# Attention over a graph, one core: a semaphore per head for the stacked queries and keys, and a new table of which of a batch's 48 units carries which side work

## The chip, the cores and the metric

One core of a Trainium2 chip runs the whole program once. The metric is device time in microseconds from the first to the last instruction of the launch, as the median of several executions. TensorE is written PE below, its weight loads PEld, VectorE DVE, ScalarE ACT, GpSimd POOL, SyncE SP. SP issues all DMAs of this kernel.

## The reference, cut to what matters

```python
h = relu(layernorm(x))                       # x: 16 x 512 x 384
q, k, v = h @ Wq + bq, h @ Wk + bk, h @ Wv + bv   # 12 heads of 32
scores = q k^T / sqrt(32) + beta * adj       # per head, 512 x 512
scores = where(adj > 0, scores, -9e15)
x = x + softmax(scores) @ v                  # the attention layer, L0
h = relu(layernorm(x))
x = x + digcn(h, adj)                        # two graph-convolution layers, L1
```

The change touches the first layer alone. The second one is a separate stage behind it, and none of its instructions is added, removed or moved.

## The kernel before, in words

`attention_phase` runs its 16 batches one after the other. A batch is 48 **units**: 3 groups of 4 heads, for each group 4 blocks of 128 query rows, and in each block the 4 heads one by one (`unit(n)`: group n // 16, block n // 4 % 4, head 4 * group + n % 4). Unit n of a batch is, in this text, the stretch on PE from its scores matmul to that of unit n + 1, and S(n) is the time at which that matmul starts. In a unit PE computes the scores of one head and one block (L369, 128x512), four transposes of the softmax numerators of unit n - 3 (L380), and whatever side work the tables put there. DVE adds the mask and takes the row minimum ("shift", L616), ACT takes the exponential (L502), and the transposed block is copied out of PSUM by ACT (L495) or, for the units in `DVE_UNITS`, by DVE (L625). The scores go to two PSUM banks in turn, so S(n) waits for the shift of unit n - 2.

The side work of a batch is dealt over its units by hand-written tables:

- `QK_STEPS[t]`: six steps of three matmuls (L338) that project the queries and keys of group t. Groups 1 and 2 belong to the batch itself, group 0 to the next batch. ACT moves each finished half one unit later (`move_qk`, L475) and DVE splits off its low part two units later (`split_qk`, L556).
- `V_STEPS`: twelve steps of three matmuls (L345) for the next batch's values; DVE moves each finished quarter (`move_v`, L565).
- `OUT_STEPS`: the four transposes of the previous batch's output (L420), each scaled by DVE one unit later (L585). The four use one PSUM bank, so each waits for the scaling of the one before.
- `STATS_STEPS`, `AGGR_STEPS`, `Z_STEPS`: on DVE the layer-norm statistics (L530, L537) and the normalised rows (L542) of the next batch. `HT_STEPS`: their transposes on PE (L332).
- Every eighth unit (3, 11, 19, ...) PE also runs 64 small matmuls for the context (L396).

Each engine runs its own list strictly in the order in which the code writes it; on DVE the side work of a unit stands ahead of that unit's shift.

The projected group is rearranged by SP: `stack_group` (L221) waits for both splits of the group and then issues 16 DMAs, four for each head, that build `a_stack`. Before the change all 16 increase one semaphore of the group, and PE waits at the first unit of the group (0, 16, 32) until all 16 have landed. In SP's list stands, for a batch: the load of the next batch's x (L231), the stack of group 1, the stores of x1 (L241), loads of x and of the adjacency (L243, L247), the stack of group 2, the stack of the next batch's group 0; and then again the load of x for the batch after.

```python
if r == 0 and h % HG == 0:
    pe.wait_ge(stack_in[t], b * 16 * DMAS_PER_GROUP + 16 * DMAS_PER_GROUP)
if prev or n >= 2:
    pe.wait_ge(shifted, b * UN + n - 1)
```

## Time and profile before

| | |
|---|---|
| median of 3 runs | 2426.15 us (2425.77 to 2426.6) |
| the profiled execution | 2425.03 us, its span 2423.3 us |
| attention stage | from 38.0 us (first scores) to 1146.6 us (last output transpose) |
| one batch in the middle | about 68.4 us, S(0) to the next S(0) |
| PE, DVE, ACT, POOL busy | 97%, 76%, 58%, 38% of the span |
| granted TensorE clock | mean 0.991 |

The page's slices show PE at nine tenths or more from the second slice to the end, and the DMA engines at five to six tenths during the attention stage. The sections that follow are about the attention stage. "Idle before" in a row is time in which the engine did nothing ahead of that instruction, with what ended the wait behind the arrow; starts of consecutive instructions on one engine give the time that a piece of work takes in the stream.

### The profile page before, as it was taken

How to read it: one execution, taken by the hardware profiler on the slowest of the kernel's cores; microseconds unless marked ns; L12 is line 12 of the kernel's file. 1: busy time of each engine (PE TensorE's matmuls, PEld its weight loads, DVE VectorE, ACT ScalarE, POOL GpSimd, SP SyncE). 2: the span in 40 equal slices, each digit the busy share in tenths (PEclk: the TensorE clock that was granted, in tenths of full speed). 3: DMA queues.
4: the chain of work that ended last, by engine and by line, in shares of the span. 5: the costliest groups of instructions: out<-in, count | busy, mean ns of one | idle time of the engine just before them, and what ended most of it. 6: DMA issues, size and time to landing. Idle time of an engine off the chain costs nothing.

```text
span 2423.3 us, 59812 instructions
## 1 busy us (share of the span) xinstructions
PE 2343.9 (97%) x19446; PEld 2153.1 (89%) x19446; DVE 1833.5 (76%) x4567; ACT 1397.3 (58%) x3174; POOL 924.0 (38%) x957
## 2 busy tenths in 40 slices
PE   6999999999999999997999999999999999999998
PEld 5888888888888888885899999999999999999998
DVE  4777777777777777775768778788687786977867
ACT  3888888888888888886333343333333333333232
POOL 2223332133233331220344545454454545454544
PEclk8999999999999999998999999999999999999999
DMA  5466556555566556544301002010020100101000
GB/s 149 113 161 162 139 140 159 135 125 135 141 162 153 141 145 157 130 104 123 104 18 45 27 18 70 17 44 26 17 70 0 61 26 18 60 9 58 30 1 27
DMA packets 123598, 207.14 MB, mean 85 GB/s; under 512 B 18416, under 2 KB 63984, under 8 KB 123376
## 3 DMA queue, kind: packets, MB, share of 16 engines
q1 hardware_dynamic: 123376, 204.28, 32.2%
q8 instruction: 127, 2.08, 0.4%
q14 instruction: 95, 0.78, 0.1%
HBM read 78.39 MB, written 25.17 MB: 43 GB/s over the span
## 4 chain that ended last, share of the span: by engine, by line
PE 45%; DVE 3%; issue 3%; POOL 1%; ACT 0%; DVEq 0%; POOLq 0%; ACTq 0%
PE b_ps_rows L979 22%; PE b_ps_mixed L1012 11%; PE b_ps_u L966 8%; PE b_ps_t L996 2%; PE b_ps_t L952 1%; DVE b_z L1147 1%; PE b_ps_u L971 1%; POOL b_at_diag L882 1%; DVE b_h_lo L1153 1%; DVE b_bn_m L1225 0%; DVE b_mixed L1218 0%; POOL b_rows L896 0%; POOL b_rstd_x L860 0%; DVE b_at L1205 0%; ACT b_at L1090 0%
## 5 line engine op out<-in xcount | busy, mean ns | idle before, releaser
L502 ACT ACTIVATE a_probs<-a_probs,a_neg_max 128x512 f32<-128x512 f32 x768 | 555.0, 724 | 79.8 <-DVE a_neg_max L616 76.9
L380 PE MATMUL a_ps_probs_t<-a_ident,a_probs 128*128 128x128 f32 x3072 | 463.2, 273 | 4.7 <-ACT a_probs_t L495 3.9
L380 PEld LDWEIGHTS a_ps_probs_t<-a_ident,a_probs 128*128 128x128 f32 x3072 | 379.1, 141 | 80.3 <-ACT a_probs L502 6.8
L896 POOL TENSOR_TENSOR b_rows<-b_full,b_rows 128x384 fp32r<-128x384 f32 x256 | 278.4, 1087 | 351.8 <-ACT b_rows L1083 351.7
L979 PE MATMUL b_ps_rows<-b_w_hi,b_h_lo 128*128 128x384 f32 x1152 | 401.6, 349 | 0.0
L495 ACT ACTIVATE a_probs_t<-a_ps_probs_t 128x512 f32<-128x512 f32 x576 | 342.9, 595 | 87.9 <-PE a_ps_probs_t L380 85.4
L979 PE MATMUL b_ps_rows<-b_w_hi,b_h_hi 128*128 128x384 f32 x1152 | 387.6, 336 | 0.0
L979 PE MATMUL b_ps_rows<-b_w_lo,b_h_hi 128*128 128x384 f32 x1152 | 387.5, 336 | 0.0
L369 PE MATMUL a_ps_scores<-a_stack 128*128 128x512 f32 x768 | 341.0, 444 | 33.5 <-DMA a_stack<-a_qk_src 29.1
L616 DVE CUSTOM_DVE_ANT_0 a_probs<-a_ps_scores,a_neg_adj_odd 128x512 f32<-128x512 f32 x384 | 260.0, 685 | 104.6 <-PE a_ps_scores L369 97.8
L616 DVE CUSTOM_DVE_ANT_0 a_probs<-a_ps_scores,neg_adj_or_x 128x512 f32<-128x512 f32 x384 | 259.7, 684 | 90.7 <-PE a_ps_scores L369 88.2
L1083 ACT ACTIVATE b_rows<-b_full 128x384 fp32r<-128x384 f32 x256 | 134.2, 524 | 322.5 <-DVE b_full L1200 320.7
L319 POOL TENSOR_TENSOR a_x<-a_x,a_x_res 128x384 f32<-128x384 f32 x64 | 65.3, 1020 | 557.3 <-DVE a_x L585 557.3
L1012 PE MATMUL b_ps_mixed<-b_rows,b_at 128*128 128x384 f32 x1152 | 227.1, 340 | 0.2 <-DVE b_w_lo L1124 0.2
L979 PEld LDWEIGHTS b_ps_rows<-b_w_lo,b_h_hi 128*128 128x128 f32 x1152 | 217.1, 188 | 0.0
L979 PEld LDWEIGHTS b_ps_rows<-b_w_hi,b_h_lo 128*128 128x128 f32 x1152 | 216.7, 188 | 0.4 <-DVE b_full L1200 0.4
L979 PEld LDWEIGHTS b_ps_rows<-b_w_hi,b_h_hi 128*128 128x128 f32 x1152 | 216.4, 188 | 0.0
L369 PEld LDWEIGHTS a_ps_scores<-a_stack 128*128 128x128 f32 x768 | 145.5, 190 | 68.4 <-DVE a_neg_max L616 29.1
L889 POOL TENSOR_TENSOR b_rstd_m<-b_var_m,b_minus_half 128x1 f32<-128x1 f32 x128 | 99.3, 775 | 268.8 <-DVE b_var_m L1234 268.8
L1012 PEld LDWEIGHTS b_ps_mixed<-b_rows,b_at 128*128 128x128 f32 x1152 | 199.5, 188 | 0.5 <-DVE b_w_lo L1124 0.5
L882 POOL TENSOR_TENSOR b_at_diag<-b_at,b_masks 128x256 fp32r<-128x256 f32 x256 | 189.8, 762 | 9.6 <-DVE b_at L1205 8.2
L1200 DVE TENSOR_TENSOR b_full<-b_ps_rows,b_bias 128x384 f32<-128x384 f32 x256 | 141.8, 554 | 66.5 <-PE b_ps_rows L979 66.1
(139 smaller groups left out, 4823.2 us busy)
## 6 DMA issues: line engine op xcount, KB each, us to landing
a_stack<-a_qk_src SPq DMA_DIRECT2D x768, 128.0 KB, 2.6
adj_or_delta<-in_adj_dram SPq DMA_DIRECT2D x16, 1024.0 KB, 8.9
x_or_own<-in_x_dram SPq DMA_DIRECT2D x16, 768.0 KB, 4.5
a_x_res<-in_x_dram SPq DMA_DIRECT2D x16, 768.0 KB, 4.8
x_dram<-a_x SPq DMA_DIRECT2D x64, 192.0 KB, 2.0
out_dram<-z_or_y SPq DMA_DIRECT2D x64, 192.0 KB, 2.3
b_adj_even<-in_adj_dram SPq DMA_DIRECT2D x8, 1024.0 KB, 5.2
b_adj_odd<-in_adj_dram SPq DMA_DIRECT2D x8, 1024.0 KB, 7.6
```

Of the source, the lines that this page charges most:

```text
L369: nc.tensor.matmul(ps_scores[n % 2][:, :], stack[:, h, 0, cols(r)], stack[:, h, 1, :], start=True, stop=True).then_inc(scores_mm, 1)
L380: last = nc.tensor.transpose(ps_probs_t[u % 2][:, cols(k)], probs[:, u % 4, cols(k)], ident[:, :])
L495: act.activation(probs_t[:, u % RING, :, :], ps_probs_t[u % 2][:, :].rearrange("p (k q) -> p k q", k=R), ACT.Copy).then_inc(pt_by_act, 1)
L502: act.activation(probs[:, n % 4, :], probs[:, n % 4, :], ACT.Exp, scale=-1.0, bias=neg_max[:, n:n + 1], accum_out=row_sum[:, par, r, h:h + ...
L616: nc.vector.tensor_tensor_reduce(out=probs[:, n % 4, :], in0=ps_scores[n % 2][:, :], in1=neg_adj[par][:, r], scale=1.0, scalar=3.0e38, op0 ...
L882: last = pool.tensor_tensor(at_diag[:, r, side, :, :], at[:, r, :, r, :].bitcast(F32), masks[:, side, :].unsqueeze(1).to_broadcast([P, 2, ...
L896: pool.tensor_tensor(rows[:, m, 1, r, :], full[:, k % 4, :], rows[:, m, 0, r, :].bitcast(F32), ALU.subtract).then_inc(rows_lo, 1)
L966: last = nc.tensor.matmul(ps_u[r % 2][:, first:N], h_part[a][:, c, cols(r)], h_part[b][:, c, first:N], start=(c == 0 and n == 0), stop=(c ...
L979: last = nc.tensor.matmul(ps_rows[k % 2][:, 0:D], h_part[a][:, c, cols(r)], w_part[b][:, l, m, c, :], start=(c == 0 and n == 0), stop=(c = ...
L1012: last = nc.tensor.matmul(ps_mixed[r % 2][:, 0:D], weights[:, a, :], rows[:, side, b, k, :], start=(j == 0 and n == 0), stop=(j == len(blo ...
L1083: act.activation(rows[:, m, 0, r, :], full[:, k % 4, :], ACT.Copy).then_inc(rows_hi, 1)
L1200: nc.vector.tensor_tensor(to, ps_rows[k % 2][:, 0:D], bias[:, l, m, :], ALU.add).then_inc(full_ready, 1)
```

## The change

The semaphore of a group becomes four, one for each head. PE waits for a head's four DMAs at that head's first unit (0 to 3, 16 to 19, 32 to 35) where it waited for the whole group at the first. `move_qk` waits for all four heads where it waited for the group. The tables are dealt anew, and `DVE_UNITS` has 11 entries where it had 12, so that ACT copies 37 blocks of a batch and DVE 11.

```diff
--- before.py
+++ after.py
@@ -138,7 +138,7 @@
         z_ready, ht_mm = sem("a_z_ready"), sem("a_ht_mm")
         h_hi_ready, h_lo_ready = sem("a_h_hi_ready"), sem("a_h_lo_ready")
         qk_mm, qk_hi, qk_lo = sem("a_qk_mm"), sem("a_qk_hi"), sem("a_qk_lo")
-        stack_in = [sem(f"a_stack_in{t}") for t in range(G)]
+        stack_in = [[sem(f"a_stack_in{t}_{j}") for j in range(HG)] for t in range(G)]
         v_mm, v_ready = sem("a_v_mm"), sem("a_v_ready")
         scores_mm, shifted, exp_done = sem("a_scores_mm"), sem("a_shifted"), sem("a_exp_done")
         pt_mm, pt_by_act, pt_by_dve = sem("a_pt_mm"), sem("a_pt_by_act"), sem("a_pt_by_dve")
@@ -148,7 +148,7 @@
 
 
 
-        DVE_UNITS = [2, 17, 25, 27, 29, 32, 34, 36, 37, 39, 40, 46]
+        DVE_UNITS = [2, 11, 14, 17, 20, 22, 28, 29, 35, 41, 46]
 
         def by_dve(u):
             return u % UN in DVE_UNITS
@@ -166,17 +166,17 @@
 
             return u // (R * HG), u // HG % R, (u // (R * HG)) * HG + u % HG
 
-        DMAS_PER_GROUP = HG * len(STACKED)
-
-
-
-
-        QK_STEPS = {1: [0, 1, 2, 3, 4, 5], 2: [6, 8, 10, 11, 13, 14], 0: [19, 20, 21, 23, 28, 29]}
-        OUT_STEPS = [6, 8, 9, 10]
-        STATS_STEPS, AGGR_STEPS = [0, 0, 0, 3], [2, 8, 9, 10]
-        Z_STEPS = [12, 13, 14, 15]
-        HT_STEPS = [16, 17, 18]
-        V_STEPS = [21, 24, 26, 30, 31, 33, 37, 39, 40, 42, 45, 46]
+        PER_HEAD = 16 * len(STACKED)
+
+
+
+
+        QK_STEPS = {1: [0, 1, 2, 3, 4, 5], 2: [6, 7, 8, 9, 13, 14], 0: [20, 21, 26, 29, 31, 34]}
+        OUT_STEPS = [5, 6, 7, 8]
+        STATS_STEPS, AGGR_STEPS = [0, 2, 5, 8], [4, 8, 9, 9]
+        Z_STEPS = [11, 12, 12, 13]
+        HT_STEPS = [17, 18, 19]
+        V_STEPS = [22, 23, 24, 33, 34, 36, 38, 39, 41, 42, 44, 46]
         T_LAG, PV_LAG, PV_EVERY = 3, 11, 8
         RING = 12
 
@@ -221,7 +221,7 @@
                         sp.dma_start(
                             stack[cols(s, HD), t * HG + j, :, :].bitcast(F32),
                             qk_src[cols(j, HD), ring, q:k + 1:k - q, :].bitcast(F32),
-                        ).then_inc(stack_in[t], 16)
+                        ).then_inc(stack_in[t][j], 16)
 
             def body(b, par, prev, cur, nxt):
                 c = b + 1
@@ -362,8 +362,8 @@
                     if cur:
 
                         t, r, h = unit(n)
-                        if r == 0 and h % HG == 0:
-                            pe.wait_ge(stack_in[t], b * 16 * DMAS_PER_GROUP + 16 * DMAS_PER_GROUP)
+                        if r == 0:
+                            pe.wait_ge(stack_in[t][h % HG], b * PER_HEAD + PER_HEAD)
                         if prev or n >= 2:
                             pe.wait_ge(shifted, b * UN + n - 1)
                         nc.tensor.matmul(ps_scores[n % 2][:, :], stack[:, h, 0, cols(r)], stack[:, h, 1, :],
@@ -468,10 +468,11 @@
                 act.wait_ge(qk_mm, b * 2 * G + 2 * t + m + 1)
                 if m == 0:
 
-                    if t == 2:
-                        act.wait_ge(stack_in[0], b * 16 * DMAS_PER_GROUP + 16 * DMAS_PER_GROUP)
-                    elif prev:
-                        act.wait_ge(stack_in[t + 1], b * 16 * DMAS_PER_GROUP)
+                    for j in range(HG):
+                        if t == 2:
+                            act.wait_ge(stack_in[0][j], b * PER_HEAD + PER_HEAD)
+                        elif prev:
+                            act.wait_ge(stack_in[t + 1][j], b * PER_HEAD)
                 act.activation(qk_src[:, (par + t) % 2, 2 * m, :], ps_mm[m][:, :], ACT.Identity,
                                bias=bias_qk[:, m, t:t + 1]).then_inc(qk_hi, 1)
```

The order of the instructions shows it at three places. The first is PE in the looped body at units 16 and 17 (L369 scores, L380 transposes, L332 transposes of the next batch's rows), with the semaphores that each row waits for. Before:

```order
L368 REGISTER_ALU [waits a_stack_in1]
L369 MATMUL a_ps_scores<-a_stack 128x512 [waits a_shifted]
L378 REGISTER_ALU [waits a_exp_done]
L380 MATMUL a_ps_probs_t<-a_ident,a_probs 128x128 [waits a_pt_by_act]
L380 MATMUL a_ps_probs_t<-a_ident,a_probs 128x128 x3
L426 ISA
L427 ISA [waits a_z_ready]
L332 MATMUL a_ps_mm<-a_ident,z_or_y 128x128 [waits a_out_scaled,a_v_ready,a_qk_lo]
L332 MATMUL a_ps_mm<-a_ident,z_or_y 128x128 x3
```

Now:

```order
L368 REGISTER_ALU [waits a_stack_in1_0]
L369 MATMUL a_ps_scores<-a_stack 128x512 [waits a_shifted]
L376 REGISTER_ALU [waits a_exp_done]
L380 MATMUL a_ps_probs_t<-a_ident,a_probs 128x128 [waits a_pt_by_dve]
L380 MATMUL a_ps_probs_t<-a_ident,a_probs 128x128 x3
L368 REGISTER_ALU [waits a_stack_in1_1]
L369 MATMUL a_ps_scores<-a_stack 128x512 [waits a_shifted]
L378 REGISTER_ALU [waits a_exp_done]
L380 MATMUL a_ps_probs_t<-a_ident,a_probs 128x128 [waits a_pt_by_act]
L380 MATMUL a_ps_probs_t<-a_ident,a_probs 128x128 x3
L426 ISA
```

The wait for `a_stack_in1` is now one for each head, and the first transposes of the next batch's rows stand behind unit 17's transposes instead of unit 16's.

The second is DVE at the start of the looped body, unit 0 of a batch (L530/L531 statistics, L616/L617 shift, L625/L626 copy). Before:

```order
L529 REGISTER_ALU
L530 BN_STATS a_bn<-x_or_own 128x6 x3
L612 ISA
L614 REGISTER_ALU
L616 ISA a_probs,a_neg_max<-a_ps_scores0,a_neg_adj_odd 128x512
L616 ISA a_neg_max 128x1
L612 REGISTER_ALU
L614 REGISTER_ALU
L616 ISA a_probs,a_neg_max<-a_ps_scores1,a_neg_adj_odd 128x512
L616 ISA a_neg_max 128x1
L622 REGISTER_ALU
L624 ISA
```

Now:

```order
L531 BN_STATS a_bn<-x_or_own 128x6
L613 ISA
L615 REGISTER_ALU
L617 ISA a_probs,a_neg_max<-a_ps_scores0,a_neg_adj_odd 128x512
L617 ISA a_neg_max 128x1
L613 REGISTER_ALU
L615 REGISTER_ALU
L617 ISA a_probs,a_neg_max<-a_ps_scores1,a_neg_adj_odd 128x512
L617 ISA a_neg_max 128x1
L623 REGISTER_ALU
L625 ISA
L626 COPY a_probs_t<-a_ps_probs_t0 128x512
```

Three statistics stood ahead of the first shift, now one does; it is still the first row that reads the newly loaded x, and two of the others follow later.

The third is DVE where the second half of the next batch's group 0 is split (L556/L557 from bank a_ps_mm1); SP starts the 16 stack DMAs of that group after it. Before, units 30 to 32:

```order
L612 REGISTER_ALU
L616 ISA a_probs,a_neg_max<-a_ps_scores0,a_neg_adj_odd 128x512
L616 ISA a_neg_max 128x1
L625 COPY a_probs_t<-a_ps_probs_t1 128x512
L554 REGISTER_ALU
L556 SCALAR_TENSOR_TENSOR a_qk_src<-a_ps_mm1,a_bias_qk,a_qk_src 128x512
L612 REGISTER_ALU
L616 ISA a_probs,a_neg_max<-a_ps_scores1,a_neg_adj_odd 128x512
L616 ISA a_neg_max 128x1
L612 REGISTER_ALU
L616 ISA a_probs,a_neg_max<-a_ps_scores0,a_neg_adj_odd 128x512
L616 ISA a_neg_max 128x1
```

Now, units 34 to 37 (L566 is `move_v`):

```order
L613 REGISTER_ALU
L617 ISA a_probs,a_neg_max<-a_ps_scores0,a_neg_adj_odd 128x512
L617 ISA a_neg_max 128x1
L613 REGISTER_ALU
L617 ISA a_probs,a_neg_max<-a_ps_scores1,a_neg_adj_odd 128x512
L617 ISA a_neg_max 128x1
L555 REGISTER_ALU
L557 SCALAR_TENSOR_TENSOR a_qk_src<-a_ps_mm1,a_bias_qk,a_qk_src 128x512
L613 REGISTER_ALU
L617 ISA a_probs,a_neg_max<-a_ps_scores0,a_neg_adj_odd 128x512
L617 ISA a_neg_max 128x1
L566 TENSOR_TENSOR a_v<-a_ps_mm0,a_bias_v 128x384
```

The split moved from ahead of unit 31's shift to ahead of unit 36's, and no copy stands next to it now.

## Rows read from the trace of the kernel before

**Rows 1.** Windows, one batch: us, busy us (instructions) by engine, clock, DMA share

```profile
448.80:517.00 68.20, 67.10 (x741) 57.49 (x740) 53.11 (x139) 59.41 (x145) 19.03 (x9) 1.00 0.58 144
```

**Rows 2.** Groups by line, 0 to 1170 us: count, busy, mean ns, idle before

```profile
L495 ACT ACTIVATE a_probs_t<-a_ps_probs_t 128x512 f32<-128x512 f32 x576 | 342.9, 595 | 87.9 <-PE a_ps_probs_t L380 85.4
L369 PE MATMUL a_ps_scores<-a_stack 128*128 128x512 f32 x768 | 341.0, 444 | 33.5 <-DMA a_stack<-a_qk_src 29.1 <-DVE a_neg_max L616 3.7
```

**Rows 3.** Timeline of PE, units 15 and 16 of batch 6: start, length, instruction

```profile
473.11 0.39 PE L369 MATMUL a_ps_scores<-a_stack 128*128 128x512 f32 x1
...
475.01 0.49 PE L369 MATMUL a_ps_scores<-a_stack 128*128 128x512 f32 x1 [1.08 <-DMA a_stack<-a_qk_src]
```

**Rows 4.** Timeline of PE, batch 6: S(9), S(10), context of unit 11, S(32), S(33)

```profile
463.28 0.48 PE L369 MATMUL a_ps_scores<-a_stack 128*128 128x512 f32 x1
...
464.48 0.48 PE L369 MATMUL a_ps_scores<-a_stack 128*128 128x512 f32 x1
...
467.01 1.95 PE L396 MATMUL a_ps_ctx<-a_probs_t,a_v 128*32 128x128 f32 x64
...
498.14 0.39 PE L369 MATMUL a_ps_scores<-a_stack 128*128 128x512 f32 x1
...
498.99 0.50 PE L369 MATMUL a_ps_scores<-a_stack 128*128 128x512 f32 x1
```

**Rows 5.** Timeline of PE: S(36), S(46), S(47) of batch 6, S(0) to S(2) of batch 7

```profile
503.60 0.50 PE L369 MATMUL a_ps_scores<-a_stack 128*128 128x512 f32 x1
...
515.24 0.39 PE L369 MATMUL a_ps_scores<-a_stack 128*128 128x512 f32 x1
...
516.43 0.39 PE L369 MATMUL a_ps_scores<-a_stack 128*128 128x512 f32 x1
...
517.02 0.48 PE L369 MATMUL a_ps_scores<-a_stack 128*128 128x512 f32 x1
...
518.47 0.39 PE L369 MATMUL a_ps_scores<-a_stack 128*128 128x512 f32 x1
...
520.16 0.50 PE L369 MATMUL a_ps_scores<-a_stack 128*128 128x512 f32 x1 [0.17 <-DVE a_neg_max L616]
```

**Rows 6.** Timeline of DVE, units 31 of batch 6 and 0 of batch 7

```profile
497.58 0.74 DVE L556 SCALAR_TENSOR_TENSOR a_qk_src<-a_ps_mm,a_bias_qk,a_qk_src 128x512 fp32r<-128x512 f32 x1
498.24 0.68 DVE L616 CUSTOM_DVE_ANT_0 a_probs<-a_ps_scores,neg_adj_or_x 128x512 f32<-128x512 f32 x1
...
518.02 1.48 DVE L530 BATCH_NORM_STATS2 a_bn<-x_or_own 128x6 f32<-128x384 f32 x3 [0.23 <-issue]
519.42 0.68 DVE L616 CUSTOM_DVE_ANT_0 a_probs<-a_ps_scores,a_neg_adj_odd 128x512 f32<-128x512 f32 x1
```

**Rows 7.** Timeline of SP's DMA issues: group 1 of batch 6; group 0 and x, batch 3

```profile
461.55 11.40 SPq L221 DMA_DIRECT2D a_stack<-a_qk_src  x16
...
293.25 11.41 SPq L221 DMA_DIRECT2D a_stack<-a_qk_src  x16
305.03 0.38 SPq L231 DMA_DIRECT2D x_or_own<-in_x_dram  x1
```

**Rows 8.** DMA issues by line: count, KB each, median us from issue to landing

```profile
a_stack<-a_qk_src SPq DMA_DIRECT2D x768, 128.0 KB, 2.6
...
x_or_own<-in_x_dram SPq DMA_DIRECT2D x16, 768.0 KB, 4.5
...
x_or_own<-in_L_gnn_Ws_dram SPq DMA_DIRECT2D x1, 576.0 KB, 9.1
```

**Rows 9.** Tile x_or_own, 300 to 312 us (batch 3): landing of its one load

```profile
DMA to landing us min/median/max: 4.4/4.4/4.4
```

**Rows 10.** The same, 230 to 245 us (batch 2), the slowest of the 14

```profile
DMA to landing us min/median/max: 6.3/6.3/6.3
```

**Rows 11.** Timelines of DVE in batch 0 and of PE in batch 15

```profile
40.88 1.48 DVE L530 BATCH_NORM_STATS2 a_bn<-x_or_own 128x6 f32<-128x384 f32 x3 [9.96 <-DMA x_or_own<-in_x_dram]
...
1116.71 0.79 PE L369 MATMUL a_ps_scores<-a_stack 128*128 128x512 f32 x1 [4.29 <-DMA a_stack<-a_qk_src]
```

## The prediction

> **What bounds the kernel now.** I read the windows first, then the groups by line, then the timelines of PE, DVE and SP at the places where PE idles. In the window of one batch PE is busy for 67.1 of 68.2 us while ACT has 59.4 and DVE 53.1 [rows 1], so in the attention stage PE is the bound and the other engines have slack. What can be won there is PE's own waiting, and what can be lost is a new wait of PE. The groups by line say what PE waits for ahead of a scores matmul: 29.1 us for the stack DMAs [rows 2]. The timelines give the size for one batch, from start to start. A unit with nothing but scores and transposes takes 0.59 us (S(47) to the next S(0), 516.43 to 517.02) [rows 5]. Unit 15 has nothing else either and takes 1.90 us (473.11 to 475.01), because S(16) waits for the stack [rows 3]. Over all 16 batches unit 15 is 0.8 to 2.1 us too long, 21.6 us in sum.
>
> **What each part gives.** First the wait at S(16), by which the change stands or falls. SP issues the 16 DMAs of group 1 in 11.4 us from 461.55 on [rows 7], and a DMA lands 2.6 us after its issue [rows 8]: the last one at about 475, just when PE is let go. So the four DMAs of head 3 end the wait, and heads 0 to 2 lie ready. Now only S(19) waits for head 3. Between S(16) and S(19) PE has units 16 to 18, at 0.67, 1.10 and 1.10 us 2.9 us of work, and the longest wait was 2.1. Units 7 to 15 cost as much as before within 0.6 us, since the same steps are only shuffled (unit 12 no longer has anything, unit 7 has a projection and an output). I take the whole wait as gone: **-21.6 us**. Nothing comes in its place there, since 0.8 us are left even in the slowest batch.
>
> The statistics: three of them run for 1.48 us ahead of unit 0's shift, whose scores then start their shift only at 519.42, and S(2) comes 1.69 us after S(1) where 1.36 is the pace [rows 5, 6]. Spread over units 0, 2, 5 and 8 they fit under the projections. In the 14 middle batches units 1 and 2 are over by 3.1 us in sum. In batch 0 the statistics wait for x until 40.88 [rows 11]; two fewer ahead of the first shift are 2 x 0.5 = 1.0 us. **-4.1 us**.
>
> Unit 32 takes 0.85 us (498.14 to 498.99) instead of 0.59 [rows 4]: on DVE a copy and the split of 0.74 us stand ahead of unit 31's shift, which begins at 498.24 [rows 6]. The split now comes at unit 36, under the context matmuls of unit 35, with no copy next to it: 15 x 0.25 = **-3.8 us**.
>
> The outputs: unit 9 takes 1.20 us (463.28 to 464.48) [rows 4]. Scores and transposes are 0.67 after fp32 work and three transposes 0.26, so 0.27 is a wait for the scaling of the output before it. With outputs at 5, 6, 7 and 8 each has a projection of 0.7 us ahead of it, in whose time DVE scales (0.55): 15 x 0.27 = **-4.0 us**. The price: an fp32r matmul right after fp32 ones starts 0.09 us later, and outputs in four units that also project, where three were, make one such switch more: 15 x 0.09 = **+1.4 us**. The first transpose of the next rows, a unit later, no longer meets the split of unit 16 (unit 16 was over by 1.8 us in sum): **-1.8 us**.
>
> The copy given back to ACT costs ACT 0.595 us [rows 2] and frees 0.69 on DVE; ACT has 8.8 us of slack in a batch [rows 1], so nothing on the path, except in batch 15, where no next batch feeds PE and ACT is the bound behind unit 15. There S(32) idles 4.29 us for the stack [rows 11]; by heads, the last one binds at S(35) instead, which is worth about 2, and four more ACT copies after it take 1.4 back: **-0.5 us**. The twelve waits on PE where three were, and four on ACT, are put at nothing: the units behind S(0) and S(32), which carry such a wait already, are not over by more than 0.02 us for it. If each of the nine cost that, it would be 16 x 9 x 0.02 = 3 us, my upper bound.
>
> Sum of the gains: 21.6 + 4.1 + 3.8 + 4.0 - 1.4 + 1.8 + 0.5 = **34.4 us**.
>
> **What gets late.** Group 0 of the next batch finishes its projection at unit 34 where it was 29. SP issues its 16 stack DMAs only after that split, and the load of the next x stands behind them in SP's list. The first statistic, ahead of unit 0's shift, reads that x; S(2) waits for the shift. I count from S(36). The chunk ends 1.36 us into unit 34 (0.58 + 0.78); ACT's exponential, its move and DVE's split add 2.5; units 34 and 35 last 1.88 + 2.65. So the split ends 0.7 us before S(36). From its first issue to the load of x SP needs 11.8 us (293.25 to 305.03) [rows 7], and 11.4 to 12.3 in the 14 batches. The load lands 4.4 us later in the quick case and 6.3 in the slowest [rows 9, 10]. x is there 15.2 to 17.9 us after S(36), 16.1 on average. On the other side PE needs 13.4 us from S(36) to the next S(0) (503.60 to 517.02), plus 0.61 for one more value chunk (unit 46 with one, 515.24 to 516.43, against the 0.59 of unit 47), less 0.2 of small waits; and 1.45 + 1.36 to S(2) [rows 5]: 16.6. The statistic (0.5) and the shift (0.68) have to lie before it, so x is due 15.4 us after S(36). Setting each of the 14 measured times of issue and landing against 15.4, three batches are not late, five are late by 0.1 to 0.5, and six by 0.6 to 2.5: **+10.3 us** in all. In the kernel before, the 0.23 us ahead of the first statistic is put down to issue and not to a DMA [rows 6]: there the load had time to spare. Bounds: 0, if the loads land as in the quickest batches, and 14 x 2.5 = 35, if all do as in the slowest.
>
> 34.4 - 10.3 = 24.1 us. Against the profiled execution of 2425.03 us that is 2400.9; the median of the runs is 1.1 us above that execution, so **2402 us** for the median.
>
> The Trainium skill ("DMA: Bandwidth & Descriptors", section "Anatomy of one DMA") puts a DMA at 2.0 us plus its bytes at 436 GB/s, which for 768 KB is an estimate of 3.8 us. The rows have 4.5 [rows 8], and the measurement decides; by the page's figure the load would land 0.6 us sooner than the quick ones, no batch would be late by more than 0.1 us, and the sum would be about 2392, which is rival 1.
>
> **The rivals.**
> 1. *x is in time.* The load now goes out 5 us later, when other transfers meet it than before; if it meets none, it lands after 4.4 us in every batch and the new wait is 0 to 3 us: 2392 to 2395. For it: nine of the 14 landed within 4.6 us. Against it: a landing of 4.4 with an issue 12.3 us after the first is still late.
> 2. *x is later than I think.* Each batch goes like the slowest one: +35 us, 2426, no gain. What speaks for it is that four of 14 took 5.2 us or more; nothing shows why all should. With half of them so: +20, 2412.
> 3. *Slower.* The same place, but past the point at which it eats all gains: 34.4 / 14 = 2.5 us late in each batch, x landing over 17.9 us after S(36). A load of 576 KB at the end of the stage took 9.1 us [rows 8], among other loads. If the x loads took that, each wait would grow by 4.2 us: + 14 x 4.2 = 59, **2461 us**. Against it: here only the end of the stack DMAs is around, no other large load.
> 4. *The wait for the stack only moves.* If head 3 landed at S(19) as late as it did at S(16), because its DMAs depend on the same issue times and PE comes there sooner, half of the 21.6 would stay: 2413. Against it: 2.9 us of work lie between.
> 5. *A new wait of PE for copies.* ACT now has two stretches in which it has more to do than PE (units 15 to 18 and 37 to 42), by some 1 to 2 us; the old tables had 2.6 at units 15 to 18 with a wait of 0.1. If these cost 0.3 us each: +9, 2411.
>
> **How the numbers follow.** My forecast (2397 to 2409) has 0.45; x in time 0.22; x worse, with 2410 to 2421, 0.08, and the gain nearly eaten 0.06; the stack wait that moves 0.05, copies 0.09; slower 0.05. The range of 2389 to 2416 leaves out the slow cases, 0.11, and something at the lower end. Within 0.2%, about what a measurement of this kernel can tell from no change, is 2421.3 to 2431.0: 0.06 from the gain nearly eaten. So faster 0.89, same 0.06, slower 0.05.
>
> **What would show it.** Right: unit 15 at 0.6 us; no row with a wait for the stack ahead of a scores matmul in the middle batches; SP's x load issued around unit 46 and DVE idle ahead of the first statistic with "DMA x_or_own" behind the arrow, by a different amount in each batch; S(2) waiting for the shift; middle batches at 66 to 68 us with a mean near 66.9. PE's idle time for stack DMAs falls from 29.1 to under 12. Wrong: DMA waits at S(17) to S(19); batches over 68.4 us; DVE never idle at unit 0, which would be rival 1; PE waiting for L495 or L625 in more units than now.

## The result and the profile after

| | before | after |
|---|---|---|
| median of the runs | 2426.38 us (2425.77 to 2430.09, 4 runs) | 2408.84 us (2405.63 to 2409.95, 4 runs) |
| ratio | | 0.9924, 95% interval 0.9911 to 0.9938 |
| profiled execution, its span | 2425.03, 2423.3 us | 2409.52, 2407.7 us |
| first scores matmul of batch 0, of batch 1, of batch 15 | 38.0, 106.7, 1064.3 us | 30.2, 104.2, 1052.2 us |
| a middle batch (1 to 14), mean of 14 | 68.40 us | 67.71 us |
| last output transpose (end of attention) | 1146.6 us | 1131.6 us |
| from there to the end of the span | 1276.7 us | 1276.1 us |

The change makes the kernel 17.5 us faster. That is inside the range (2389 to 2416), in the forecast direction, and 7 us short of the 24 forecast. Of the 15.5 us between the two profiled executions 15.0 lie in attention: 9.6 us in the 14 middle batches, 2.5 before them, 2.9 in batch 15. The stage behind attention takes the same time in both, within 0.6 us.

To see where a batch's time went, I took the start of every scores matmul and set the distance to the next against what a unit with the same pieces takes elsewhere (0.59 us with scores and transposes alone, as in the prediction, and so on for units with a projection, a context or an output). What is left over, in sum over the 14 middle batches, is PE's waiting:

| unit | before | after | what PE waits for |
|---|---|---|---|
| 1 and 2 | 3.3 | 14.5 | the shift of unit 0 |
| 5 | 0.0 | 0.9 | ACT's move of a context |
| 9 | 3.8 | 0.0 | scaling of an output |
| 15 | 18.0 | 0.0 | the stack of group 1 |
| 16 and 17 | 1.7 | 6.4 | before: the split of group 2; after: mainly ACT's copy |
| 32 | 3.6 | 0.0 | a shift behind a copy and the split |
| 40 | 1.0 | 0.0 | a shift |

Three waits (units 15, 9 and 32) are gone as meant and a small one at unit 40 with them; the growth at units 1 and 2 and at units 16 and 17 took 16 us back. The page's busy times, to begin with, say little of this:

```profile
PE 2333.8 (97%) x19446; PEld 2147.0 (89%) x19446; DVE 1827.5 (76%) x4551; ACT 1412.3 (59%) x3190; POOL 926.0 (38%) x957
```

PE has the same 19446 matmuls and the same share of 97% as before. Nor does a single batch in the windows (same columns as in [rows 1]):

```profile
442.10:510.20 68.10, 66.81 (x739) 57.27 (x738) 52.70 (x138) 60.37 (x146) 19.03 (x9) 1.00 0.58 144
```

ACT has one instruction and 1.0 us more, DVE one instruction and 0.4 us less than in [rows 1]. The copy that went over (0.6 on ACT, 0.7 on DVE) explains that in part. The clock is full in both. The groups by line, up to 1155 us (columns as in [rows 2]), show the wait that moved:

```profile
L496 ACT ACTIVATE a_probs_t<-a_ps_probs_t 128x512 f32<-128x512 f32 x592 | 350.5, 592 | 58.4 <-PE a_ps_probs_t L380 58.4
L369 PE MATMUL a_ps_scores<-a_stack 128*128 128x512 f32 x768 | 340.1, 443 | 22.2 <-DVE a_neg_max L617 19.2 <-DMA a_stack<-a_qk_src 3.1
```

ACT's copies (L495 before) take as long as in [rows 2] and are 16 more in number. PE's idle time ahead of scores was 33.5 us there, 29.1 of it for the stack DMAs and 3.7 for the shift. Now it is 22.2: 3.1 for the DMAs and 19.2 for the shift (L616 before is L617 now). The wait for the shift ends it, not one for data from memory, and one has to ask what the shift waits for. The view of waits answers, for the middle batches alone (106.7 to 1036 us; who waits, for whom: sum, times, longest). Before:

```profile
PEld a_ps_scores L369 <- DVE a_neg_max L616: 24.7, 40, 1.6
...
PE a_ps_scores L369 <- DMA a_stack<-a_qk_src: 14.0, 13, 1.5
...
PEld a_ps_probs_t L380 <- ACT a_probs_t L495: 2.9, 13, 0.2
```

After:

```profile
DVE a_bn L531 <- DMA x_or_own<-in_x_dram: 24.6, 14, 2.8
...
PEld a_ps_scores L369 <- DVE a_neg_max L617: 16.7, 14, 2.2
...
PE a_ps_scores L369 <- DVE a_neg_max L617: 10.8, 12, 1.8
...
PEld a_ps_probs_t L380 <- ACT a_probs_t L496: 5.1, 14, 0.4
```

The row of the stack DMAs has no successor. DVE now waits 14 times in 14 batches for the load of x, 24.6 us in all, which the trace of before does not show in these batches. Batch 6 gives one of the 14 in its order. SP's timeline (start, length of the group of issues):

```profile
496.00 11.64 SPq L221 DMA_DIRECT2D a_stack<-a_qk_src  x16
...
508.54 0.39 SPq L231 DMA_DIRECT2D x_or_own<-in_x_dram  x1
```

DVE, start, length, instruction and idle time before it:

```profile
513.79 0.56 DVE L531 BATCH_NORM_STATS2 a_bn<-x_or_own 128x6 f32<-128x384 f32 x1 [2.78 <-DMA x_or_own<-in_x_dram]
514.26 0.67 DVE L617 CUSTOM_DVE_ANT_0 a_probs<-a_ps_scores,a_neg_adj_odd 128x512 f32<-128x512 f32 x1
```

And PE, S(0), S(1) and S(2) of batch 7:

```profile
510.23 0.48 PE L369 MATMUL a_ps_scores<-a_stack 128*128 128x512 f32 x1
...
511.68 0.39 PE L369 MATMUL a_ps_scores<-a_stack 128*128 128x512 f32 x1
...
515.00 0.50 PE L369 MATMUL a_ps_scores<-a_stack 128*128 128x512 f32 x1 [1.79 <-DVE a_neg_max L617]
```

S(0) is done at 510.7, but its shift starts at 514.26, since the statistic ahead of it in DVE's order waits for x, which landed 5.1 us after its issue at 508.54. S(2) needs the bank of that shift and starts 3.32 us after S(1), where [rows 5] has 1.69. The same holds in every middle batch: S(2) starts 1.33 to 1.35 us after x has landed, while the landing itself wanders from 15.35 to 17.27 us after S(36) of the batch before.

The second new wait is at unit 17. PE, S(14) to S(18) of batch 6, with the transposes of block 14 and of the next rows:

```profile
466.24 0.39 PE L369 MATMUL a_ps_scores<-a_stack 128*128 128x512 f32 x1
...
467.60 0.40 PE L369 MATMUL a_ps_scores<-a_stack 128*128 128x512 f32 x1
...
468.20 0.48 PE L369 MATMUL a_ps_scores<-a_stack 128*128 128x512 f32 x1
...
468.98 0.49 PE L369 MATMUL a_ps_scores<-a_stack 128*128 128x512 f32 x1
469.52 0.66 PE L380 MATMUL a_ps_probs_t<-a_ident,a_probs 128*128 128x128 f32 x4
470.02 0.60 PE L332 MATMUL a_ps_mm<-a_ident,z_or_y 128*128 128x128 f32 x4
470.43 0.50 PE L369 MATMUL a_ps_scores<-a_stack 128*128 128x512 f32 x1
```

Unit 15 takes 0.60 us where it took 1.90 [rows 3]. ACT meanwhile:

```profile
467.59 0.72 ACT L503 ACTIVATE a_probs<-a_probs,a_neg_max 128x512 f32<-128x512 f32 x1
...
468.32 0.67 ACT L476 ACTIVATE a_qk_src<-a_ps_mm,a_bias_qk 128x512 fp32r<-128x512 f32 x1
468.89 0.58 ACT L496 ACTIVATE a_probs_t<-a_ps_probs_t 128x512 f32<-128x512 f32 x1
```

And DVE:

```profile
466.86 0.69 DVE L617 CUSTOM_DVE_ANT_0 a_probs<-a_ps_scores,neg_adj_or_x 128x512 f32<-128x512 f32 x1 [0.33 <-PE a_ps_scores L369]
...
469.02 0.75 DVE L557 SCALAR_TENSOR_TENSOR a_qk_src<-a_ps_mm,a_bias_qk,a_qk_src 128x512 fp32r<-128x512 f32 x1
```

This is one chain: the scores of unit 14 (466.24), their shift on DVE (466.86), their exponential on ACT (467.59), behind it ACT's move of group 2 (468.32) and only then the copy of block 12 (468.89 to 469.47). The transposes of block 14, in unit 17, need the bank that this copy empties: they start at 469.52. The split on DVE, which waits for the move, starts at 469.02 and ends at 469.77. The transposes of the next rows need it too, but PE comes to them only at 470.02, so it doesn't idle for the split here: the split is next in line behind the copy. Units 15 and 16 have too little work for PE to cover the chain.

### The profile page after: what moved, and what is told of

It reads as the page before. It is cut to its first block, busy times and chain, and to the rows that moved or that the text cites. A ratio compares the mean times of both kernels' runs of the same rounds, so it can differ in the third digit from the quotient of the medians.

```text
span 2407.7 us, 59938 instructions
## 1 busy us (share of the span) xinstructions
PE 2333.8 (97%) x19446; PEld 2147.0 (89%) x19446; DVE 1827.5 (76%) x4551; ACT 1412.3 (59%) x3190; POOL 926.0 (38%) x957
## 4 chain that ended last, share of the span: by engine, by line
PE 44%; DVE 4%; issue 3%; POOL 1%; ACT 0%; DVEq 0%; POOLq 0%; ACTq 0%
PE b_ps_rows L980 22%; PE b_ps_mixed L1013 11%; PE b_ps_u L967 8%; PE b_ps_t L997 2%; PE b_ps_t L953 1%; DVE b_z L1148 1%; PE b_ps_u L972 1%; DVE b_h_lo L1154 1%; DVE b_bn_m L1226 1%; DVE b_mixed L1219 1%; POOL b_at_diag L883 1%; POOL b_rows L897 0%; POOL b_rstd_x L861 0%; DVE b_mv_m L1231 0%; DVE b_at L1206 0%
## 5 line engine op out<-in xcount | busy, mean ns | idle before, releaser
L380 PE MATMUL a_ps_probs_t<-a_ident,a_probs 128*128 128x128 f32 x3072 | 462.1, 273 | 6.1 <-ACT a_probs_t L496 4.8
L380 PEld LDWEIGHTS a_ps_probs_t<-a_ident,a_probs 128*128 128x128 f32 x3072 | 374.6, 141 | 85.0 <-ACT a_probs L503 7.1
L496 ACT ACTIVATE a_probs_t<-a_ps_probs_t 128x512 f32<-128x512 f32 x592 | 350.5, 592 | 58.4 <-PE a_ps_probs_t L380 58.4
L369 PE MATMUL a_ps_scores<-a_stack 128*128 128x512 f32 x768 | 340.1, 443 | 22.2 <-DVE a_neg_max L617 19.2
L617 DVE CUSTOM_DVE_ANT_0 a_probs<-a_ps_scores,a_neg_adj_odd 128x512 f32<-128x512 f32 x384 | 260.2, 686 | 89.7 <-PE a_ps_scores L369 85.8
L617 DVE CUSTOM_DVE_ANT_0 a_probs<-a_ps_scores,neg_adj_or_x 128x512 f32<-128x512 f32 x384 | 260.5, 686 | 77.1 <-PE a_ps_scores L369 75.7
L369 PEld LDWEIGHTS a_ps_scores<-a_stack 128*128 128x128 f32 x768 | 145.0, 189 | 54.3 <-issue 22.4
```

The costliest lines, as they stand in the source:

```text
L369: nc.tensor.matmul(ps_scores[n % 2][:, :], stack[:, h, 0, cols(r)], stack[:, h, 1, :], start=True, stop=True).then_inc(scores_mm, 1)
L380: last = nc.tensor.transpose(ps_probs_t[u % 2][:, cols(k)], probs[:, u % 4, cols(k)], ident[:, :])
L496: act.activation(probs_t[:, u % RING, :, :], ps_probs_t[u % 2][:, :].rearrange("p (k q) -> p k q", k=R), ACT.Copy).then_inc(pt_by_act, 1)
L617: nc.vector.tensor_tensor_reduce(out=probs[:, n % 4, :], in0=ps_scores[n % 2][:, :], in1=neg_adj[par][:, r], scale=1.0, scalar=3.0e38, op0 ...
```

## The experiments

Each kernel ran with runs of the kernel before on its chip: the first four share a median of 2424.98 us (2420.44 to 2429.12, 17 runs), the last four 2423.87 us (2420.97 to 2431.35, 15 runs). Between the first four and the last four, the ratio to before is the fairer comparison; differences of medians are given beside it.

### 1. The statistics behind the first shifts

After, with

```diff
-        STATS_STEPS, AGGR_STEPS = [0, 2, 5, 8], [4, 8, 9, 9]
+        STATS_STEPS, AGGR_STEPS = [2, 3, 5, 8], [4, 8, 9, 9]
```

> The changed kernel with its first two statistics at units 2 and 3 instead of 0 and 2, nothing else. In the changed kernel's trace S(2) of the 14 middle batches comes 13.1 us later in sum than the pace of unit 1 allows, and DVE idles ahead of the first statistic until the load of x lands. Theory A: the shift of unit 0 stands behind a statistic whose x has not landed; taking the statistic out of unit 0 lets S(2) go in time, and the time falls by 11 to 15 us (13.1, and in batch 0 up to a few us more, since 7.5 us of its unit 1 are the same wait), to about 2396. Rival: unit 0 waits for something else (the mask that POOL prepares, the previous batch's value chunk), and the statistic only happens to stand there: no change from 2409 (within 2 us), and unit 1 stays at 2.3 us.

Measured: 2398.25 us (2396.16 to 2401.81), ratio 0.9886 [0.9872, 0.9901]. The row of the first statistic, in the groups by line of the middle batches, here:

```profile
L531 DVE BATCH_NORM_STATS2 a_bn<-x_or_own 128x6 f32<-128x384 f32 x55 | 30.4, 552 | 0.0
```

In after:

```profile
L531 DVE BATCH_NORM_STATS2 a_bn<-x_or_own 128x6 f32<-128x384 f32 x56 | 31.1, 555 | 24.6 <-DMA x_or_own<-in_x_dram 24.6
```

The 24.6 us of waiting are gone, and the excess of unit 1 (13.0 us in after) with them, as is the 1.5 of unit 2. Every middle batch now takes 66.6 to 66.9 us, where they scattered from 66.9 to 68.8. In the profile attention ends at 1120.8, 10.8 us sooner than in after. So the whole wait of units 1 and 2 was the load of x, reaching PE through the one statistic ahead of the shift. Unit 17 keeps its 4.7 us. Up to the start of batch 15 the gain is 15.5 us (1036.7 against 1052.2); batch 15 then takes 4.7 us longer than in after. Of that, 4.1 are at units 32 to 35: counted from S(0), PE reaches S(32) 1.6 us sooner there, while the last stack DMA lands 1.9 us later (experiment 8 takes this up).

### 2. The semaphore alone

The tables and twelve copies of before, with the semaphores of the change:

```diff
-        DVE_UNITS = [2, 11, 14, 17, 20, 22, 28, 29, 35, 41, 46]
+        DVE_UNITS = [2, 17, 25, 27, 29, 32, 34, 36, 37, 39, 40, 46]
...
-        QK_STEPS = {1: [0, 1, 2, 3, 4, 5], 2: [6, 7, 8, 9, 13, 14], 0: [20, 21, 26, 29, 31, 34]}
-        OUT_STEPS = [5, 6, 7, 8]
-        STATS_STEPS, AGGR_STEPS = [0, 2, 5, 8], [4, 8, 9, 9]
-        Z_STEPS = [11, 12, 12, 13]
-        HT_STEPS = [17, 18, 19]
-        V_STEPS = [22, 23, 24, 33, 34, 36, 38, 39, 41, 42, 44, 46]
+        QK_STEPS = {1: [0, 1, 2, 3, 4, 5], 2: [6, 8, 10, 11, 13, 14], 0: [19, 20, 21, 23, 28, 29]}
+        OUT_STEPS = [6, 8, 9, 10]
+        STATS_STEPS, AGGR_STEPS = [0, 0, 0, 3], [2, 8, 9, 10]
+        Z_STEPS = [12, 13, 14, 15]
+        HT_STEPS = [16, 17, 18]
+        V_STEPS = [21, 24, 26, 30, 31, 33, 37, 39, 40, 42, 45, 46]
```

> The kernel before with the four semaphores of a group, its tables and its 12 copies on DVE as before. Theory A: the wait at S(16) falls away whole and nothing stands behind it: 21.6 us less, 2404 to 2406. Theory B: the wait at S(16) covered others, above all that of the next rows' transposes in unit 16 for the split of group 2 (ACT's move at unit 15, DVE's split at unit 16), which by the durations comes about 0.9 us after PE would want it: only some 0.5 us of 1.35 is won in a batch, 8 to 12 us, 2415 to 2419, and units 16 and 17 grow by about 0.9 us in sum.

Measured: 2422.4 us (2419.86 to 2425.94), ratio 0.9989 [0.998, 0.9997]: 2.6 us of the 21.6, less than even theory B, right in its mechanism, had said. In the profile attention ends 4.6 us sooner than before, 1.8 of it from the middle batches and 2.9 from batch 15. The excess of unit 15 fell from 18.0 to 0.0, as it did in after, and that of unit 16 rose from 1.7 to 17.8. In its waits of the middle batches:

```profile
PEld a_ps_mm L332 <- DVE a_qk_src L557: 18.1, 14, 1.3
...
PE a_ps_mm L332 <- DVE a_qk_src L557: 14.8, 14, 1.1
```

PE is let through S(16) 1.3 us sooner and then stands 1.15 us longer at the first transposes of the next rows, in unit 16, for the split of group 2. The wait for the stack had covered nearly all of the one for the split. By the medians, the semaphore alone is worth an eighth of the wait that it removes.

### 3. The tables alone

After, with one semaphore for a group, as before:

```diff
-        stack_in = [[sem(f"a_stack_in{t}_{j}") for j in range(HG)] for t in range(G)]
+        stack_in = [sem(f"a_stack_in{t}") for t in range(G)]
...
-                        if r == 0:
-                            pe.wait_ge(stack_in[t][h % HG], b * PER_HEAD + PER_HEAD)
+                        if r == 0 and h % HG == 0:
+                            pe.wait_ge(stack_in[t], b * 16 * DMAS_PER_GROUP + 16 * DMAS_PER_GROUP)
```

> The kernel before with the new tables and the 11 copies, but one semaphore for a group. Theory: S(16) waits again for the last of 16 DMAs, by about 1.4 us, which also hides the 0.47 us that units 16 and 17 of the changed kernel are too long; so about 0.9 us a batch more than the changed kernel, plus 2 or 3 us in batches 0 and 15: 2422 to 2427, the same as the kernel before. Rival: the tables alone bring most of it (shorter stalls at units 2, 9 and 32, the stack out earlier), then it stands near 2412.

Measured: 2440.04 us (2432.96 to 2446.87), ratio 1.0062 [1.0045, 1.0079]: 15 us slower than before, where I had expected no loss. Unit 15 has 26.8 us (18.0 before), units 1 and 2 15.0. Its waits, and the group of the statistic:

```profile
PE a_ps_scores L369 <- DMA a_stack<-a_qk_src: 21.6, 13, 2.2
```

```profile
L530 DVE BATCH_NORM_STATS2 a_bn<-x_or_own 128x6 f32<-128x384 f32 x56 | 31.0, 554 | 25.3 <-DMA x_or_own<-in_x_dram 25.3
```

Two things follow. The wait for x is the tables' doing and has nothing to do with the semaphores: 25.3 us of DVE here, 24.6 in after. And units 16 and 17, 6.4 us in after, have 0.8 + 1.0 here: with PE held at S(16) for the stack, the copy and the split are in time. That the stack wait grew by 0.6 us a batch can be read from the two traces, in means over the middle batches, counted from S(0). The split of group 1 ends at 13.95 where it ended at 12.75, since the wait for x lies ahead of it. The last DMA of the stack lands at 27.5 and not at 26.15. PE, however, reaches S(15) at 25.1 and not at 24.4: between S(6) and S(15) it makes up 0.4 us, of which the output wait of unit 9 that the tables remove is 0.27. So the stack is 1.3 us later and PE only 0.7, and the difference is waited for.

### 4. Group 0 projected sooner

After, so that the split of group 0, and with it SP's list, comes four units sooner:

```diff
-        QK_STEPS = {1: [0, 1, 2, 3, 4, 5], 2: [6, 7, 8, 9, 13, 14], 0: [20, 21, 26, 29, 31, 34]}
+        QK_STEPS = {1: [0, 1, 2, 3, 4, 5], 2: [6, 7, 8, 9, 13, 14], 0: [20, 21, 26, 28, 29, 30]}
```

> The changed kernel with the second half of the next batch's group 0 projected at units 28, 29 and 30 instead of 29, 31 and 34, the statistics where they are. The split, SP's 16 stack DMAs and the load of x behind them all come about 4 us earlier. Theory A (x arrives too late because it stands behind the stack in SP's list, and the stack behind a late split): the 13.1 us of waiting at S(2) vanish, and the split next to two copies costs 0.2 to 0.5 us a batch around unit 32: 2398 to 2404. Rival (the time is lost in ACT and DVE anywhere in the batch, not to x): no gain, 2409 or more because of three bare units in a row.

Measured: 2412.83 us (2411.1 to 2416.05), ratio 0.9948 [0.9935, 0.996]. The group of the statistic and, below, the waits of the middle batches:

```profile
L531 DVE BATCH_NORM_STATS2 a_bn<-x_or_own 128x6 f32<-128x384 f32 x55 | 30.4, 553 | 1.5 <-issue 1.5
```

```profile
PEld a_ps_probs_t L380 <- DVE a_probs_t L626: 11.3, 27, 0.4
...
PEld a_ps_scores L369 <- DVE a_neg_max L617: 5.4, 14, 0.4
```

The wait for x is gone (24.6 us of idle time have become 1.5, put down to issue), by the other end: the load goes out sooner, because the split that SP's list waits for comes sooner. So the place of that split is what made x late. The statistic still stands in unit 0 here, and the excess of units 1 and 2 is gone as well. But units 32, 33 and 34 now cost 1.5 + 8.2 + 6.1 us, 1.1 a batch where I had expected 0.2 to 0.5: the split stands on DVE next to the copies of blocks 28 and 29, and PE waits for them. The gain of one is the price of the other. Moving the reader of x (experiment 1) costs next to nothing (1.4 us at unit 31 are new there); moving the load costs more than it gives.

### 5. The copy given back to DVE

Experiment 1, with twelve copies on DVE again:

```diff
-        DVE_UNITS = [2, 11, 14, 17, 20, 22, 28, 29, 35, 41, 46]
+        DVE_UNITS = [2, 9, 11, 14, 17, 20, 22, 28, 29, 35, 41, 46]
```

> The kernel of e1_stats_later with unit 9 added to DVE_UNITS, so that DVE copies 12 blocks of a batch again and ACT 36. In e1, units 16 and 17 of the middle batches are 6.3 us too long in sum, PE waiting there for an ACT copy. Theory A (a chain: scores of unit 14, shift, exponential, ACT's move of group 2, copy of block 12, while PE has the short units 15 and 16): the amount of ACT's work elsewhere does not matter, the 6.3 us stay within 1, and the time stays at that of e1, 2398. Theory B (one copy too many on ACT; it comes to unit 15 with a backlog): the wait shrinks by half or more, 3 to 6 us less, 2392 to 2395.

Measured: 2401.3 us (2397.28 to 2402.2), ratio 0.9897 [0.988, 0.9915], against 0.9886 [0.9872, 0.9901] of experiment 1: by the times the two can't be told apart. The traces can: unit 17 rose from 4.7 to 8.3 us. The waits of the middle batches, here:

```profile
PEld a_ps_probs_t L380 <- ACT a_probs_t L496: 8.5, 14, 0.6
```

In experiment 1:

```profile
PEld a_ps_probs_t L380 <- ACT a_probs_t L496: 6.9, 21, 0.4
```

One copy less for ACT did not shorten the wait for ACT, so it is not the sum of ACT's work that counts. Theory A had said that the wait would stay within 1 us; it grew by 3.6. The traces show how. DVE and ACT in batch 6 of experiment 1, the shift of unit 13 and the exponential of unit 14:

```profile
458.05 0.68 DVE L617 CUSTOM_DVE_ANT_0 a_probs<-a_ps_scores,neg_adj_or_x 128x512 f32<-128x512 f32 x1
...
459.81 0.72 ACT L503 ACTIVATE a_probs<-a_probs,a_neg_max 128x512 f32<-128x512 f32 x1
```

And here, with the added copy and the exponential of unit 13:

```profile
458.52 0.69 DVE L626 COPY a_probs_t<-a_ps_probs_t 128x512 f32<-128x512 f32 x1
...
459.51 0.68 DVE L617 CUSTOM_DVE_ANT_0 a_probs<-a_ps_scores,neg_adj_or_x 128x512 f32<-128x512 f32 x1
...
460.23 0.73 ACT L503 ACTIVATE a_probs<-a_probs,a_neg_max 128x512 f32<-128x512 f32 x1 [0.30 <-DVE a_neg_max L617]
...
460.95 0.71 ACT L503 ACTIVATE a_probs<-a_probs,a_neg_max 128x512 f32<-128x512 f32 x1
```

Counted from S(14), which is 458.46 there and 459.32 here, the copy makes the shift of unit 13 start 0.6 us later. The exponential of unit 13, for which ACT now idles, follows, and that of unit 14 starts at 1.64 and not at 1.36. This is so in all 14 middle batches, and PE loses 0.26 a batch at unit 17. So the chain runs through DVE, and it begins one unit earlier than theory A had it.

### 6. The old tables with the next rows a unit later

Experiment 2, with the transposes of the next rows a unit later, as in the change:

```diff
-        QK_STEPS = {1: [0, 1, 2, 3, 4, 5], 2: [6, 8, 10, 11, 13, 14], 0: [19, 20, 21, 23, 28, 29]}
+        QK_STEPS = {1: [0, 1, 2, 3, 4, 5], 2: [6, 8, 10, 11, 13, 14], 0: [20, 21, 22, 23, 28, 29]}
...
-        HT_STEPS = [16, 17, 18]
-        V_STEPS = [21, 24, 26, 30, 31, 33, 37, 39, 40, 42, 45, 46]
+        HT_STEPS = [17, 18, 19]
+        V_STEPS = [22, 24, 26, 30, 31, 33, 37, 39, 40, 42, 45, 46]
```

> The kernel of e2_sem_only (old tables, a semaphore per head) with the next rows' transposes at units 17, 18, 19 instead of 16, 17, 18, the first half of group 0 at 20, 21, 22 instead of 19, 20, 21 and the first value chunk at 22 instead of 21. In e2 PE waits 17.8 us in sum in unit 16 for the split of group 2. Theory: the semaphore per head pays only if PE has something else to do in unit 16; with the transposes one unit later the 17.8 us become the 0.45 a batch that the changed kernel has in units 16 and 17, so 10 to 12 us less than e2's 2422: 2410 to 2413. Rival (PE would wait in any case in this stretch, for ACT or DVE, whatever stands in unit 16): 2418 to 2422.

Measured: 2417.81 us (2415.15 to 2420.79), ratio 0.9972 [0.9963, 0.9982]: 4.6 us less than experiment 2 by the medians and 4.1 by the ratios, where I had expected 10 to 12. Unit 16 fell from 17.8 to 1.6 us, but unit 17 has 9.4 and unit 19 3.6:

```profile
PEld a_ps_probs_t L380 <- ACT a_probs_t L496: 15.0, 41, 0.7
```

This is the third wait in a row at the same place: stack, then split, then ACT's copy. Each one hid the next. What the semaphore gives depends on how far PE's next needs lie behind; of the 18 us at unit 15, 13 are still paid here, and 4.7 in the tables of the change.

### 7. ACT's copy ahead of its move

Experiment 1, with the second move of group 2 behind the copy of the same unit on ACT:

```diff
-                            if cur and n == QK_STEPS[t][C * m + C - 1] + 1:
+                            if cur and n == QK_STEPS[t][C * m + C - 1] + 1 and (t, m) != (2, 1):
                                 move_qk(b, par, t, m, prev)
...
+                    if cur and n == QK_STEPS[2][2 * C - 1] + 1:
+                        move_qk(b, par, 2, 1, prev)
```

> The kernel of e1_stats_later with ACT's move of group 2's second half (unit 15) behind the copy of block 12 instead of ahead of it. Theory A (the chain of e5): the copy is done 0.57 us sooner, so the wait of 4.7 us in sum at unit 17 goes; but the split of group 2 comes 0.5 us later, and with it the shift of unit 16 and the transposes of the next rows, which gives 0.3 to 0.5 a batch back at units 17 and 18: 2396 to 2401. Theory B (ACT's load): the order of two of its instructions changes nothing at unit 17.

Measured: 2406.19 us (2404.82 to 2407.78), ratio 0.9923 [0.9906, 0.9939], slower than experiment 1 by 8 us, outside the 2396 to 2401 expected. The wait for the copy at unit 17 is gone, but that unit now has 15.2 us in place of 4.7:

```profile
PEld a_ps_mm L332 <- DVE a_qk_src L559: 12.5, 14, 0.9
...
PE a_ps_mm L332 <- DVE a_qk_src L559: 9.1, 14, 0.7
```

The split, two places down the chain, is late in the copy's stead. So the order on ACT does set unit 17, as expected, but both results of that chain are due there at nearly the same time, and exchanging them only exchanges the waits. I had expected 0.3 to 0.5 us a batch for the later split; it cost 0.75.

### 8. The last stack ahead of the weights

Experiment 1 has its largest remaining wait in batch 15, at units 34 and 35 (3.9 + 2.4 us). There SP issues seven loads for the next stage ahead of the stack of group 2:

```diff
+                if cur:
+                    if prev:
+                        sp.wait_ge(scores_mm, b * UN)
+                        sp.sem_inc(settled_sp, 1)
+                    stack_group(b, par, 2)
                 if cur and not nxt:
...
-                if cur:
-                    if prev:
-                        sp.wait_ge(scores_mm, b * UN)
-                        sp.sem_inc(settled_sp, 1)
-                    stack_group(b, par, 2)
```

> The kernel of e1_stats_later with SP issuing, in the last batch only, the stack of group 2 ahead of the seven loads for the next stage, which stood ahead of it. In the last batch of e1, S(34) to S(36) wait 6.3 us for the stack of group 2, and SP issues that group's first DMA some 5 us after the first of the seven loads. Theory: the last batch is bounded by when SP gets to that stack; it is issued 5 us sooner and the 6.3 us go: 4 to 6 us less than e1, 2392 to 2394; the weights land later but still ahead of their use. Rival: ACT is the bound of the last batch, and the wait only gives it time to catch up: within 1 us of e1.

SP's timeline in batch 15, experiment 1:

```profile
1065.45 0.52 SPq L253 DMA_DIRECT2D z_or_y<-in_L_gnn_Wl_dram  x1
...
1067.43 2.33 SPq L257 DMA_DIRECT2D neg_adj_or_x<-x_dram  x4
1070.03 18.10 SPq L221 DMA_DIRECT2D a_stack<-a_qk_src  x16
```

And here:

```profile
1064.94 11.08 SPq L221 DMA_DIRECT2D a_stack<-a_qk_src  x16
1076.12 0.52 SPq L258 DMA_DIRECT2D z_or_y<-in_L_gnn_Wl_dram  x1
...
1077.80 8.02 SPq L262 DMA_DIRECT2D neg_adj_or_x<-x_dram  x4
```

Measured: 2392.19 us (2391.56 to 2393.6), ratio 0.9866 [0.985, 0.9883]. The sixteen issues take 11.08 us where they took 18.10, and start 5 us sooner; the last of them is out at 1076.0 and not at 1088.1. Of the 6.3 us at units 34 and 35 some 0.5 are left, and attention ends at 1111.4 (1120.8 in experiment 1), with nothing given back behind it. This is the fastest version here, 32 us below before and faster than after, whose ratio was 0.9924 [0.9911, 0.9938]. Against experiment 1, which ran among the first four, the gain is 6.1 us by the medians and 4.8 by the ratios, and the two intervals overlap at their ends. The profile says 9.4, of which 5.7 are at units 34 and 35, 1.5 at units 32 and 33 and 2.2 behind the last scores. But the profiled execution of experiment 1 was its slowest, 3.6 us above its median. What the change of order does at units 34 and 35 is shown; how much it is worth is known only as 5 to 9 us.

## Why the prediction came out as it did

The direction and the range were right, and x came late as foreseen, but the gain was booked too high: 24.1 us were forecast and 17.5 came. In the middle batches 18.6 us were forecast and 9.6 came. Of the 9.0 missing, 6.5 are units 16 and 17 and 4.0 are units 1 and 2; small gains elsewhere gave 1.5 back. In the first and the last batch together 5.5 were forecast and 5.4 came, and that was luck: the gain at the start of batch 0 (point 7) and new waits in batch 15 (point 8) were not in the sum and nearly cancel.

1. *The wait at S(16): right in place and size, wrong in worth.* Unit 15 lost all of its 18.0 us in the middle batches, no wait for a stack appears at S(17) to S(19), and rival 4 (it only moves to head 3) did not happen. But "I take the whole wait as gone" counted the 21.6 us in full, and only said that no stack DMA would come in its place. **This is the step that failed**: the term of -21.6 us as a whole gain, together with the one that gave 1.8 more for unit 16. I forecast that units 16 and 17 would lose their 1.8 us, and they became 4.7 longer. Experiment 2 has it bare: with the semaphore alone 18.0 us vanish at unit 15 and 16.1 appear at unit 16. Experiment 3 shows the reverse: with the stack wait back, units 16 and 17 have 1.8 us. The 0.1 us of rival 5's "old tables had 2.6 at units 15 to 18 with a wait of 0.1" was measured under the cover of the very wait that the change removes. That was to be read there and was not.
2. *Rival 5* was right in its first stretch (0.3 us a batch, units 15 to 18, as it said) and wrong in its second: units 37 to 42 have no wait. And its reason, the amount of ACT's work, does not hold: with one copy less for ACT the wait grew (experiment 5). What counts is the order of a chain through both engines (experiments 5 and 7).
3. *The load of x: right in mechanism, too small in size.* SP issues the load in units 44 to 46, DVE idles on it ahead of the first statistic, by a different amount in each batch, and S(2) waits for the shift. Unit 1 is over by 13.0 us where 10.3 was forecast. From the end of the split to the landing of x are 15.85 to 17.76 us, 16.7 on average, and the split ends 0.5 us before S(36), not 0.7: x is there 16.26 us after S(36) on average, against a forecast of 16.1. It is due 15.33 us after S(36) and not 15.4: without the wait S(2) starts 16.66 us after S(36) (experiment 1), and it follows the landing by 1.33. So the 2.7 us missing, 0.2 a batch, lie mostly in the later end of the split. By experiment 1 the whole wait, units 1 and 2 together, was worth 10.6 us of the medians, 9 by the ratios, since batch 15 gave a part of it back.
4. *The load's own duration.* The estimate of 3.8 us for this load came from the Trainium skill ("DMA: Bandwidth & Descriptors", section "Anatomy of one DMA"), which gives its fit for DMAs issued over the GpSimd path. This load is issued by SP, so the fit was not made for it, and the prediction didn't say so. In after the load takes 4.5 to 5.8 us in the middle batches, with a median of 4.7 on the page of the profile. Rival 1, for which the estimate spoke, did not come: the load is late in every batch.
5. *The statistics: 4.1 us forecast, not seen.* Two of three left unit 0, but the third still waits for x, so the 1.8 us at unit 1 went under in the new wait, and the 1.5 us at unit 2 stayed as they were. They did go when the first statistic left unit 0 too (experiment 1), and also with it in unit 0 when x came in time (experiment 4): the term is real, but it can't be had beside the wait.
6. *Units 32 and 9:* 3.6 and 3.8 us in the middle batches, forecast 3.5 and 3.8. The price of one more switch, 1.3, is in the pace of the units that the excess is measured against. Small gains elsewhere, under 0.6 us a unit, equal it.
7. *Batch 0* starts its scores 7.8 us sooner, for it no longer waits for all heads of group 0: experiment 2, with the semaphores alone, starts them at 30.7, and experiment 3, without them, at 37.3. I had not forecast that. Most of it is lost at unit 1 (1.8 to 7.9 us; 9.0 in experiment 2), where the shift still waits for a statistic of the next x.
8. *Batch 15:* 2.9 us gained, about 2 forecast. S(32) no longer waits (unit 31: 4.6 to 0.5 us), and the wait is at units 34 and 35, 3.7 us, as the prediction had it. What it did not have: unit 3 is 1.5 us longer than before, inside its context matmuls and for no wait that the trace names (the idle time is put down to issue), and at unit 8 PE now idles 1.5 us for the scaling of an output, while 2.0 us at unit 7 are gone. Why was not tried. The load list ahead of the stack, which experiment 8 removes, I had left as given.

## What to carry to other kernels

A wait that ends last covers the waits behind it. Before its whole length is booked as gain, find out for the next two or three needs of that engine when they would have been met, with the wait taken out; here the answer was 2.6 of 21.6 us for the semaphore alone, and the new deal of the steps around it, 15 us slower by itself, made 17.5 of the two together. A load that stands behind a long list of issues should have its first reader placed by the time at which it lands, and not where the reader's work happens to fit, since everything behind the reader on its engine waits too: two entries in a table were worth another 10.6 us by the medians.

## What the chip showed that I had not expected

- SP's issuing stalled behind large loads. The 16 stack issues of batch 15 take 11.08 us ahead of the three weight loads and 18.10 right behind them. Single issues in the trace show where: 5.4 us pass between the 14th and the 15th of them (1081.52 to 1086.90). In experiment 8 the four loads behind the weights, L262, have such a gap instead, 5.2 us between the second and the third, and take 8.02 us where L257 took 2.33 in experiment 1. So in both orders the stall comes behind the loads and hits what stands there; I had taken SP's pace as its own. Which resource runs out was not tried.
- The stage behind attention, whose work no kernel here touches, took 1276.1 us in after's profile and 1279.2 in experiment 1's, and among the first four 1279.0 in experiment 2 and 1276.1 in experiment 3. Differences of 3 us between the spans of two profiles therefore mean nothing unless they show up inside attention.
- With no load on the path the 14 middle batches repeat within 0.3 us (66.6 to 66.9 in experiment 1); with x on it they scatter by 1.9. Here, equal batches that differed were a sign that a transfer was on the path.
